# Stage three's input transposed by DMA instead of by TensorE, in an eight-core attention and feed-forward kernel

## The diff under test

The normalized x2 tile in bf16 goes to DRAM as it is, by rows (`x2b_sp`), from a ring of four tiles. Stage three loads a block of 512 tokens by 1024 features with one DMA transpose into `xfm`, laid out as eight chunks of 128 features by 512 tokens. TensorE's transposes, ScalarE's copies and the store of `xfm_sp` are gone.

```diff
-    xfm_sp = dtmp("xfm_sp", [NB, 128, 4096], BF16)
+    x2b_sp = dtmp("x2b_sp", [NTOK, DM], BF16)
...
-    x2bf = at("x2bf", o + 64512, 2 * 1024, BF16)
-    xfmst = at("xfmst", o + 68608, 2 * 1024, BF16)
+    x2bf = at("x2bf", o + 64512, 4 * 1024, BF16)
...
-        def store_xfm(t):
-            i, n = ring(t, 2)
-            b, j = divmod(t, 4)
-            wt(sy, "s_xev", t + 1)
-            sy.dma_start(out=xfm_sp[b, :, j * 1024:(j + 1) * 1024],
-                         in_=xfmst[:, i * 1024:(i + 1) * 1024]).then_inc(d_xfo[i], 16)
+        def store_x2bf(t):
+            i, n = ring(t, 4)
+            wt(sy, "s_x2bf", t + 1)
+            sy.dma_start(out=x2b_sp[t * 128:(t + 1) * 128, :],
+                         in_=x2bf[:, i * 1024:(i + 1) * 1024]).then_inc(d_xbo[i], 16)
 
         def load_xfm(b):
+
             i, n = ring(b, 2)
-            for k in range(2):
-                wt(sy, d_xfo[k], 16 * (2 * b + 2))
-            sy.dma_start(out=xfm[:, i * 4096:(i + 1) * 4096], in_=xfm_sp[b, :, :]).then_inc(d_xfm[i], 16)
+            for k in range(4):
+                wt(sy, d_xbo[k], 16 * (b + 1))
+            sy.dma_start_transpose(out=xfm[:, i * 4096:(i + 1) * 4096].rearrange("p (c t) -> p c t", c=8),
+                                   in_=x2b_sp[b * 512:(b + 1) * 512, :]).then_inc(d_xfm[i], 16)
...
             for t in range(4 * b, 4 * b + 4):
+                store_x2bf(t)
                 store_x2(t)
-                store_xfm(t)
...
-        def x2_transposes(t):
-            wt(te, "s_x2bf", t + 1)
-            wt(te, "s_xev", t)
...
-            j = (t % 2) * 1024
-            for c in range(8):
-                mm = te.transpose(pT[:, c * 128:(c + 1) * 128], x2bf[:, j + c * 128:j + (c + 1) * 128], ident[:])
-            mm.then_inc(S["s_xT"], 1)
...
-                    x_ = (b % 2) * 4096 + c * 128
-                    mm = te.matmul(pb[4 + n % 2][:], w1[:, w_:w_ + 128],
-                                   bass.AP(xfm, x_, [[8192, 128], [1024, 4], [1, 128]]),
+                    x_ = (b % 2) * 4096 + c * 512
+                    mm = te.matmul(pb[4 + n % 2][:], w1[:, w_:w_ + 128], xfm[:, x_:x_ + 512],
                                    start=(c == 0), stop=(c == 7))
...
-        def x2_evict(t):
-            i, n = ring(t, 2)
-            wt(sc, "s_xT", t + 1)
-            if n:
-                wt(sc, d_xfo[i], 16 * n)
...
-            sc.copy(xfmst[:, i * 1024:(i + 1) * 1024], pT[:]).then_inc(S["s_xev"], 1)
...
         def x2_bf16(t):
             i, k = t % 4, (NT + t) % 8
             wt(ve, "s_rs", NT + t + 1)
-            wt(ve, "s_xT", t - 1)
+            if t >= 4:
+                wt(ve, d_xbo[i], 16 * (t // 4))
...
-            ve.tensor_scalar(x2bf[:, (t % 2) * 1024:(t % 2 + 1) * 1024], xr[:, i * 1024:(i + 1) * 1024],
+            ve.tensor_scalar(x2bf[:, i * 1024:(i + 1) * 1024], xr[:, i * 1024:(i + 1) * 1024],
                              mv[:, 2 * k:2 * k + 1], rstd[:, k:k + 1], ALU.subtract, ALU.mult).then_inc(S["s_x2bf"], 1)
```

More of the change, by code:

```diff
@@ L200, in build_program @@
     d_x2o = sems("d_x2o", 4)
-    d_xfo = sems("d_xfo", 2)
+    d_xbo = sems("d_xbo", 4)
     d_w1 = sems("d_w1", 8)
@@ L210, in build_program @@
              "s_lk s_hd s_lkT s_lkt "
-             "s_lba s_lbd s_g s_gsi s_q s_gat s_sim s_sma s_att s_wo s_xb s_pre s_x2bf s_x2f s_x2b s_xT s_xev "
+             "s_lba s_lbd s_g s_gsi s_q s_gat s_sim s_sma s_att s_wo s_xb s_pre s_x2bf s_x2f s_x2b "
              "s_w1 s_h1 s_w2 s_pr3 s_no3").split()
@@ L690, in emit_tensor @@
                         linkv_unit(u)
-                if b and e == 2:
-                    x2_transposes(4 * b - 1)
                 if e >= lag:
@@ L699, in emit_tensor @@
                 wo_mm(4 * b + i, 1)
-                if i:
-                    x2_transposes(4 * b + i - 1)
                 if i < 2 and b + 1 < NB:
@@ L711, in emit_tensor @@
                     te.wait_ge(d_w1[ci // 4], 16 * 4)
-                if b == 0 and ci == 4:
-                    x2_transposes(NT - 1)
                 if n < 2:
@@ L786, in gate_silu @@
                           bias=prm[:, P_BG + e:P_BG + e + 1]).then_inc(S["s_gsi"], 1)
-        def x2_evict(t):
-            i, n = ring(t, 2)
-            wt(sc, "s_xT", t + 1)
-            if n:
-                wt(sc, d_xfo[i], 16 * n)
-            if t == 0:
-                sc.wait_ge(d_vst[1], 16 * 11)
-            sc.copy(xfmst[:, i * 1024:(i + 1) * 1024], pT[:]).then_inc(S["s_xev"], 1)
         def x2_f32(t):
@@ L813, in emit_scalar @@
                     x2_f32(4 * b - 1)
-                    x2_evict(4 * b - 1)
             for i in range(4):
@@ L817, in emit_scalar @@
                     x2_f32(4 * b + i - 1)
-                    x2_evict(4 * b + i - 1)
         for b in range(NB):
@@ L824, in emit_scalar @@
                     x2_f32(NT - 1)
-                    x2_evict(NT - 1)
                 wt(sc, "s_w1", n + 1)
@@ L919, in x2_bf16 @@
             wt(ve, "s_rs", NT + t + 1)
-            wt(ve, "s_xT", t - 1)
+            if t >= 4:
+                wt(ve, d_xbo[i], 16 * (t // 4))
             if t == 0:
                 ve.wait_ge(d_vst[0], 16 * 11)
-            ve.tensor_scalar(x2bf[:, (t % 2) * 1024:(t % 2 + 1) * 1024], xr[:, i * 1024:(i + 1) * 1024],
+                ve.wait_ge(d_vst[1], 16 * 11)
+            ve.tensor_scalar(x2bf[:, i * 1024:(i + 1) * 1024], xr[:, i * 1024:(i + 1) * 1024],
                              mv[:, 2 * k:2 * k + 1], rstd[:, k:k + 1], ALU.subtract, ALU.mult).then_inc(S["s_x2bf"], 1)
```

## The program it belongs to

```python
def layer(x):                                  # x: (8, 4096, 1024) float32
    x = layernorm(x + attn(x))
    return layernorm(x + ffn(x))

def attn(x):                                   # groups of 256 tokens
    normed = layernorm(x) * norm_g + norm_b
    v, gate = split(silu(normed @ W_h + b_h))  # 2048 columns each
    qk = silu(normed @ W_qk + b_qk)            # 128 columns
    quad_q, lin_q, quad_k, lin_k = heads(qk)
    a = square(relu(quad_q @ quad_k.T / 256 + rel_bias))     # in each group
    lin_kv = lin_k.T @ v / n                   # over all tokens
    out = gate * (a @ v + lin_q @ lin_kv)
    return out @ W_o + b_o + x

def ffn(x):
    return relu(x @ W1 + b1) @ W2 + b2         # 1024 -> 4096 -> 1024
```

## The kernel as it stood

| | before |
|---|---|
| time, median of 3 (lowest to highest) | 1767.77 us (1766.61 to 1767.77) |
| profiled execution: its time; span of the slowest core | 1767.12 us; 1765.6 us |
| granted TensorE clock, mean of a core | 0.994 to 0.998 |
| busy: TensorE, VectorE, ScalarE, GpSimd | 97%, 31%, 26%, 18% of the span |
| chain that ended last | PE 95%, DMA 2%, POOL 1%, DVE 1%, issue 1% |
| of it on TensorE: W2 (L744), W1 (L720), gate (L634), transposes of x2 (L681) | 25%, 24%, 13%, 1% |
| one 128x512 matmul, mean, at L634, L720 and L744 | 379 ns |

### One profiled run, no edit

One profiled execution on the slowest core, in us unless ns is written; L12 is line 12 of the kernel. 1 busy time (PEld: TensorE's weight loads), 2 busy tenths in 40 slices (PEclk: granted clock), 3 DMA queues, 4 the chain that ended last, 5 costly groups with the idle time before them and its releaser, 6 DMA issues.

```text
span 1765.6 us, 24474 instructions; the slowest of 8 cores (1760.0 to 1765.6 us)
## 1 busy us (share of the span) xinstructions
PE 1717.7 (97%) x8576; PEld 819.3 (46%) x8576; DVE 548.8 (31%) x947; ACT 467.6 (26%) x716; POOL 314.7 (18%) x494
## 2 busy tenths in 40 slices
PE   3899999999999999999999999999999999999998
PEld 1344444445555555555444444444444444444443
DVE  3466654353454453553401102011020110201102
ACT  2344444322323323223240220402204022030220
POOL 3444341021322322312300001000010000100001
PEclk9899999999999999999999999999999999999999
DMA  7868763638577577565681201112011120110201
GB/s 173 181 143 181 189 164 90 167 99 151 137 172 137 134 171 147 134 153 126 139 243 49 72 30 46 45 48 72 27 47 46 49 72 25 49 47 25 72 1 48
DMA packets 61654, 180.98 MB, mean 103 GB/s; under 512 B 6752, under 2 KB 10848, under 8 KB 60512
## 3 DMA queue, kind: packets, MB, share of 16 engines
q1 hardware_dynamic: 46416, 149.77, 27.2%
q0 software_dynamic: 15120, 29.63, 13.7%
HBM read 147.92 MB, written 69.47 MB: 123 GB/s over the span
## 4 chain that ended last, share of the span: by engine, by line
PE 95%; DMA 2%; POOL 1%; DVE 1%; issue 1%; ACT 0%; SPq 0%; POOLq 0%; DVEq 0%; ACTq 0%
PE pb L744 25%; PE pb L720 24%; PE pb L634 13%; PE pb L569 12%; PE pb L668 12%; PE pb L656 3%; PE pb L579 2%; PE pb L650 2%; DMA xfm_sp<-xfmst 1%; DMA xs<-x 1%; PE pb L539 1%; PE pb L681 1%; PE pb L550 1%; POOL n0s L451 0%; DVE nfm L846 0%
## 5 line engine op out<-in xcount | busy, mean ns | idle before, releaser
L720 PE MATMUL pb<-xfm,w1s 128*128 128x512 bf16 x2048 | 443.7, 379 | 2.7 <-ACT h L827 2.7
L827 ACT ACTIVATE h<-pb,prms 128x512 bf16<-128x512 f32 x256 | 175.8, 687 | 650.9 <-PE pb L720 650.9
L720 PEld LDWEIGHTS pb<-xfm,w1s 128*128 128x128 bf16 x2048 | 200.2, 98 | 244.1 <-issue 3.1
L958 DVE TENSOR_TENSOR xr<-pb,xr 128x512 f32<-128x512 f32 x64 | 44.3, 692 | 719.1 <-PE pb L744 719.1
L569 PE MATMUL pb<-wvs,nfm 128*128 128x512 bf16 x1024 | 248.8, 387 | 0.1
L634 PE MATMUL pb<-nfm,wgs 128*128 128x512 bf16 x1024 | 240.6, 379 | 0.0
L744 PE MATMUL pb<-w2a,h 128*128 128x512 bf16 x1024 | 231.5, 379 | 0.0
L668 PE MATMUL pb<-wos,gated 128*128 128x512 bf16 x1024 | 226.1, 379 | 0.0
L238 POOL TENSOR_SCALAR veps<-mv 128x1 f32<-128x1 f32 x96 | 21.8, 227 | 1008.8 <-DVE mv L233 1007.8
L744 PEld LDWEIGHTS pb<-w2a,h 128*128 128x128 bf16 x1024 | 100.2, 98 | 120.8
L569 PEld LDWEIGHTS pb<-wvs,nfm 128*128 128x128 bf16 x1024 | 100.3, 100 | 117.2 <-issue 12.9
(11 more groups left out here) (62 smaller groups left out, 1068.7 us busy)
## 6 DMA issues: line engine op xcount, KB each, us to landing
v_sp<-vst SPq DMA_DIRECT2D x32, 512.0 KB, 9.7
vb<-v_sp SPq DMA_DIRECT2D x32, 512.0 KB, 9.6
xr<-x SPq DMA_DIRECT2D x32, 512.0 KB, 17.6
x_sp<-xr SPq DMA_DIRECT2D x32, 512.0 KB, 3.5
xr<-x_sp SPq DMA_DIRECT2D x32, 512.0 KB, 7.4
out<-xr SPq DMA_DIRECT2D x32, 512.0 KB, 2.6
xt<-x SPq DMA_DIRECT2D x24, 512.0 KB, 7.5
w_sp<-w POOLq DMA_DIRECT2D x32, 256.0 KB, 15.9
```

The costliest lines, as they stand in the source:

```text
L720: mm = te.matmul(pb[4 + n % 2][:], w1[:, w_:w_ + 128], bass.AP(xfm, x_, [[8192, 128], [1024, 4], [1, 128]]), start=(c == 0), stop=(c == 7))
L827: sc.activation(h1[:, ci * 512:(ci + 1) * 512], pb[4 + n % 2][:], AF.Relu, bias=prm[:, P_B1 + ci:P_B1 + ci + 1]).then_inc(S["s_h1"], 1)
```

## On the chip

New time over old: 0.990, so faster.

| | before | after |
|---|---|---|
| time, median of 4 (lowest to highest) | 1767.65 us (1766.61 to 1767.77) | 1749.47 us (1748.83 to 1750.02) |
| ratio after to before, 95% interval | | 0.990 [0.9885, 0.9915] |
| profiled execution: its time; span of the slowest core | 1767.12; 1765.6 us | 1749.52; 1748.0 us |
| TensorE busy | 1717.7 us | 1703.2 us |

The kernel is 18.2 us faster, and the predicted 1750.7 us is 1.2 us from the measured time.

The account below looks back on a forecast made before the run. TensorE, busy for 97% of the span, was taken to bound the kernel; 14.4 us of transposes and a 2.66 us stall sum to 17.1 us off 1767.8, giving 1750.7 us, range 1747 to 1776.

Parts of the forecast that it names:

- one group of eight transposes: TensorE's stream, stage two: each group holds it 0.45 us; taking out 32 of them saves 14.4 us.
- The second term, a stall: Last group of transposes: TensorE's 2.66 us idle behind ScalarE's tile 31 copy, waiting for a store, goes too.
- The sum: Whole kernel: transposes taken off TensorE and the stall together save 17.1 us.
- The strongest way to a slower end: Start of stage three: block 0's transposing load exceeds 26.7 us; beyond about 44 the gain is eaten; slower 0.23.
- some 150 us of slack: Stage three's later blocks: requested some 150 us ahead of use, so their DMA transposes may be slow and still hide.
- Reading x2 as one run of columns instead of four pieces: Stage three's W1 products: reading 512 columns in one run should not change a product; gate products take the same 379 ns.

## Looking back

### Why the prediction was right

**The main cause: TensorE's stream lost 14.3 us of transposes.** The kernel is bound by TensorE, busy for 97% of the span with hardly a wait in the second stage. The prediction took one group of eight transposes as 0.45 us, from the distance between two starts, times 32 groups: 14.4 us. Stage two became 13.8 us shorter, from 544.7 to 530.9 us, which is 31 groups, and the last group, 0.45 us, stood in stage three; all eight cores agree to 0.1 us. With the transposes alone put back into the changed kernel, their result unread, stage two was 544.7 us again on every core and the time 1763.0 us, 13.7 above a kernel without them on the same chip. That run also had no ScalarE copies and the contiguous read of x2, so neither of these carries this part of the gain. Multiplying the transposes' listed duration (256 times 219 ns, 56 us) would have given four times too much: a group of eight is listed as 0.61 us from first start to last end, and the next product starts 0.45 us after the first.

**The second term, a stall, was right for the slowest core, and is not a constant.** The prediction added 2.66 us for one wait at the start of stage three: ScalarE's last copy of transposed x2 waited for a store that took 17 us, and the Relu evictions behind it held up TensorE. The chain that ended last in the kernel before shows it in order of time (start us, us, what):

```profile
865.07 17.00 DMA xfm_sp<-xfmst
...
882.14 0.04 ACT xfmst L795
...
883.05 0.70 ACT h L827
...
883.89 45.05 PE pb L720 x208
```

In the kernel before that wait was 0.5 to 2.7 us by core, and the slowest core of the one trace read had the longest; on another core the term would have been smaller. With only the last transposes and their copy moved four products later, the wait vanished on all cores, and the time fell from 1766.1 to 1763.5 us on the same chip; the interval of that ratio, 0.9976 to 1.0, holds both the forecast and no change, so there it is the trace that shows the mechanism. The run with the transposes put back, but no copy, stayed 3.1 us below the kernel before on the same chip, 1.2 to 5.1 by its interval, which excludes no change.

**The sum.** 17.1 us was forecast, 18.2 measured, with an interval of the ratio that stands for 15.0 to 20.3 us. In the two profiled executions the spans differ by 17.6: 13.8 in stage two, 3.2 in stage three and 0.6 because the slowest core began stage two earlier, at 325.0 instead of 325.6 us. Over all cores of the two traces it began at 322.3 to 325.6 us, so that 0.6 lies inside this scatter and is not shown to be an effect of the change.

**The strongest way to a slower end did not come true.** It was that the transposing load of block 0, used 26.7 us after its request, runs far slower than the plain one and makes TensorE wait. The 26.7 us were read in the kernel before; in the changed kernel the slack is 25.2 us, since three of the removed groups stood between request and use, and so a landing of about 42 us would have eaten the gain, where the prediction had 44. Block 0's load landed 8.4 us after its request, 7.5 to 11.0 by core; over all eight loads the medians were 6.1 to 9.4 us by core and the longest 14.7. A plain load of the same bytes in its place, with the transposition left out, gave 1749.3 us, the same time. That the slack does hide a cost was shown by taking it away: with block 0 requested only after the second of the last four tiles, together with block 1, TensorE waited 8.5 to 12.0 us for it and the time of the single execution was 1761.8 us, 12.5 above the plain load on the same chip, where the whole gain was 16.8. For later blocks the prediction gave some 150 us of slack; its own working, three phases of 55 us, makes 166, and the changed kernel shows about 165. Nothing hangs on it.

**Reading x2 as one run of columns instead of four pieces** changed nothing, as forecast: the W1 product takes 379 ns in both kernels, and with the transposes back the W1 products spanned 829.0 us, as they did in the old layout with the stall removed (869.2 to 1698.2).

### What to carry to other kernels

Where TensorE never waits, work that leaves its stream is worth the distance between the starts around it, not its listed duration nor its share of busy time; and a DMA that took the work over cost nothing here, since its landing, beside the other traffic of that moment, was shorter than the time from its request to its use. Read that time for the tightest request (here the first block, 25 us) and not for the steady ones (about 165 us). When buffers free up late, look for an eviction queued behind a copy that waits for a store: it stops TensorE through an engine that is itself mostly idle.

### What the runs showed of the hardware

A DMA transpose of 1 MB held SyncE's queue for 3.8 to 11.0 us, where a plain load held it 0.3 us. What stands behind it in that queue starts late: the load of W2 behind block 1's was issued 8.9 us after it instead of 0.4, which cost nothing here. The eight transposing loads moved in far smaller pieces: the profiled core counted 39648 packets under 512 bytes, with plain loads 6752, for the same 181 MB; that this makes them slower is not shown. The loads landed in 6.1 to 9.4 us in the median by core, plain ones of the same bytes in 4.8 to 5.8. The Trainium skill says, under Advanced Engine Details and Errata, X-Bar Transpose (TRN2), that "TRN2 transpose DMAs are as fast as regular DMAs". These runs differ: the transposing load landed 7 to 92% later by core, and the measurement decides.

A stop of TensorE cost more than its length. With block 0 requested late, after 10.1 us of waiting, the granted clock was 0.50, the 1.2 GHz level, products took up to 634 ns instead of 379, and the W1 products lost 2.5 us more, on the other cores 1.3 to 2.3, not in the order of the waits: cores that had waited 12.0 us lost 1.3 to 1.4. Even a short wait did this on one core of the kernel before and not on another. Around 2.58 us of idle time core 6 had a granted clock of 0.73, as the mean of 6 us, with single products of 631 ns; around 2.66 us core 2 had 1.00. The W1 products of core 6 spanned 833.4 us and those of core 2 831.8, so the fall cost about 1.6 us. The Trainium skill, under TensorE: Matmul & The Clock Gate, Part 1, says of this clock that "the default state is throttled, and activity releases the throttle"; the fall to 0.50 after the idle stretch, and the return to 1.00 while TensorE worked, agree.
